# Score masks written into PSUM by ScalarE instead of by mask matmuls, with the queues of all engines in a new order

## What was changed

The two mask matmuls of each tile go. ScalarE writes the fp32 mask into banks 6 and 7 with one activation over both banks (`write_mask`), and the scores of TensorE wait for it and add to what it wrote. One pair of matmuls at the start (`open_banks`) writes both banks once. The products of the small attention branch move from banks 6 and 7 to the ring, under three new keys. The ring's order and the order of the queues of all engines are new (the diff shows TensorE's in full and the others in part). The masks are now kept as fp32, and the casts to bf16 are gone.

```diff
@@ -60,17 +59,19 @@
 END_PARTS = ((0, 2), (2, 4))
 
 RING = (
-    [("y", -2, i) for i in range(0, 4)] + [("t", 0, i) for i in range(2, 4)] + [("p", -1, 0)] + [("xt", 0, 0)] + [("p", -1, 1)]
-    + [("y", -1, i) for i in range(0, 4)] + [("t", 1, i) for i in range(0, 4)] + [("m", 0, i) for i in range(0, 4)]
-    + [("t", 2, 0)] + [("ln", -1, 0)] + [("t", 2, 1)] + [("p", 0, i) for i in range(0, 2)] + [("t", 2, i) for i in range(2, 4)]
-    + [("y", 0, i) for i in range(0, 4)] + [("p", 1, i) for i in range(0, 2)] + [("xn", -1, 0)]
-    + [("y", 1, i) for i in range(0, 2)] + [("gate", -1, i) for i in range(1, 3)] + [("val", -1, 1)] + [("t", 3, 0)]
-    + [("val", -1, 2)] + [("t", 3, i) for i in range(1, 4)] + [("y", 1, i) for i in range(2, 4)]
-    + [("p", 2, i) for i in range(0, 2)] + [("t", 4, i) for i in range(0, 2)]
+    [("y", -2, i) for i in range(0, 4)] + [("t", 0, i) for i in range(1, 3)] + [("lat", 0, 0)] + [("t", 0, 3)]
+    + [("p", -1, i) for i in range(0, 2)] + [("y", -1, i) for i in range(0, 4)] + [("t", 1, i) for i in range(0, 4)]
+    + [("m", 0, i) for i in range(0, 2)] + [("xt", 0, 0)] + [("t", 2, i) for i in range(0, 2)]
+    + [("m", 0, i) for i in range(2, 4)] + [("t", 2, 2)] + [("ln", -1, 0)] + [("p", 0, i) for i in range(0, 2)] + [("t", 2, 3)]
+    + [("y", 0, i) for i in range(0, 2)] + [("ot", 0, 0)] + [("xn", -1, 0)] + [("y", 0, i) for i in range(2, 4)]
+    + [("p", 1, i) for i in range(0, 2)] + [("y", 1, i) for i in range(0, 2)] + [("gate", -1, i) for i in range(1, 3)]
+    + [("val", -1, i) for i in range(1, 3)] + [("t", 3, i) for i in range(0, 4)] + [("ao", 0, 0)]
+    + [("y", 1, i) for i in range(2, 4)] + [("p", 2, i) for i in range(0, 2)] + [("t", 4, 0)]
 )
 RINGS = 3
 assert len(set(RING)) == len(RING)
 TILE_KEYS = ("t", "p", "y")
+ATTENTION_KEYS = ("lat", "ot", "ao")
 UNITS = L * B
 
...
         accT = sbuf("accT", [P, B * T])
         consts = sbuf("consts", [P, P])
         ident = consts[:, :]
-        rowb = sbuf("rowb", [P, 2, P], BF16)
-        maskb = sbuf("maskb", [P, 2 * W], BF16)
+        masks = sbuf("masks", [P, 2, 2 * W])
...
@@ -376,34 +381,44 @@
                 pe.wait_ge(S["xcur_ready"], k.at + 1)
                 if k.v == 1:
                     pe.wait_ge(S["a_loaded"], 7 * 16)
-                scores_read(pe, k.count(0))
-                mm(ps[0:AL, 6, 0:P], wdn_s[:, :], xcur[:, :], start=True, stop=True).then_inc(S["lat_full"], 1)
+                bank, full = ring_take(k, ("lat", 0, 0))
+                mm(bank[0:AL, 0:P], wdn_s[:, :], xcur[:, :], start=True, stop=True).then_inc(S["lat_full"], 1)
 
             def attention_qkv(k):
                 if k.at is None:
                     return
                 pe.wait_ge(S["lat_ready"], k.at + 1)
-                mm(ps[:, 6, P:2 * P], xcur[:, :], wq_s[:, :], start=True, stop=True)
-                mm(ps[:, 6, 2 * P:4 * P], lat[:, :], wup_s[:, :], start=True, stop=True).then_inc(S["a_full"], 1)
+                bank, full = ring_bank(k, ("lat", 0, 0))
+                mm(bank[:, P:2 * P], xcur[:, :], wq_s[:, :], start=True, stop=True)
+                mm(bank[:, 2 * P:4 * P], lat[:, :], wup_s[:, :], start=True, stop=True).then_inc(full, 1)
 
             def heads_to_features(k):
                 if k.at is None:
                     return
                 pe.wait_ge(S["a_o"], k.at + 1)
-                scores_read(pe, k.count(2))
-                tr(ps[:, 6, 0:P], on[:, :], ident).then_inc(S["ot_full"], 1)
+                bank, full = ring_take(k, ("ot", 0, 0))
+                tr(bank[:, 0:P], on[:, :], ident).then_inc(full, 1)
 
             def attention_project(k):
                 if k.at is None:
                     return
-                pe.wait_ge(S["ot_ready"], k.at + 1)
-                pe.wait_ge(S["gate0_read"], k.v)
-                mm(ps[:, 7, 0:P], wout_s[:, :], oT[:, :], start=True, stop=True).then_inc(S["at_full"], 1)
+                ring_emptied(pe, k, "ot", 0, 0)
+                bank, full = ring_take(k, ("ao", 0, 0))
+                mm(bank[:, 0:P], wout_s[:, :], oT[:, :], start=True, stop=True).then_inc(full, 1)
+
+
+            def open_banks():
+
+                pe.wait_ge(S["x_done"], B)
+                pe.wait_ge(S["pool_ready"], 3)
+                for e in range(2):
+                    last = mm(ps[:, 6 + e, :], ident, xsf[:, :], start=True, stop=True)
...
-                    wait(pe, S["sc_used"], k.count(off))
-                    if v == 0 and t == 0:
-                        pe.wait_ge(S["casts"], 1)
-                        pe.wait_ge(S["pool_ready"], 3)
-                        pe.wait_ge(S["x_done"], B)
-                    if t == 0 and k.at is not None:
-                        pe.wait_ge(S["a_bias"], k.at + 1)
-                    if t == 2 and k.at is not None:
-                        pe.wait_ge(S["ot_ready"], k.at + 1)
-                    if t == 3 and k.at is not None:
-                        pe.wait_ge(S["acc_done"], k.at + 1)
-                    if t == 1 and k.unit(-1):
-                        pe.wait_ge(S["x1_ready"], v)
-                    if t == 3 and k.unit(-1):
-                        pe.wait_ge(S["x_done"], v + B)
+                    pe.wait_ge(S["mask_ready"], k.count(off) + 1)
                     ring_emptied(pe, k, "t", off, 0, 1, 2, 3)
-                    for e in range(2):
-                        rows = slice(64 * e, 64 * e + 64)
-                        mm(ps[:, 6 + e, :], rowb[rows, 1 if t == 0 else 0, :], maskb[rows, :].unsqueeze(1).to_broadcast([64, PAIRS, 2 * W]),
-                           start=True, stop=False, skip_group_check=True)
...
             def turn(k):
                 weigh_tokens(k, -2, 0, 2)
+                proj(k, 1, 2, 3)
+                weigh_tokens(k, -2, 2, 4)
+                to_features(k, 0, 1, 2)
                 proj(k, 1, 3, 4)
-                weigh_tokens(k, -2, 2, 4)
+                to_features(k, 0, 2, 3)
                 latent(k)
                 proj(k, 2, 0, 1)
-                to_features(k, 0, 2, 4)
+                to_features(k, 0, 3, 4)
                 attention_qkv(k)
                 probs_to_keys(k, -1, 0, 1)
-                token_major(k, 0)
+                proj(k, 2, 1, 2)
                 probs_to_keys(k, -1, 1, 2)
                 local_scores(k, 0, 0)
                 local_scores(k, 0, 1)
                 weigh_tokens(k, -1, 0, 2)
-                proj(k, 2, 1, 2)
+                proj(k, 2, 2, 3)
                 weigh_tokens(k, -1, 2, 4)
-                proj(k, 2, 2, 3)
-                attention_out(k, 0, 7)
-                to_features(k, 1, 0, 2)
+                to_features(k, 1, 0, 1)
                 proj(k, 2, 3, 4)
-                attention_out(k, 7, 8)
+                to_features(k, 1, 1, 2)
+                attention_out(k, 0, 1)
                 proj(k, 3, 0, 1)
-                attention_out(k, 8, 11)
+                attention_out(k, 1, 10)
                 proj(k, 3, 1, 2)
-                to_features(k, 1, 2, 3)
-                attention_out(k, 11, 16)
-                to_features(k, 1, 3, 4)
+                attention_out(k, 10, 16)
+                to_features(k, 1, 2, 4)
+                proj(k, 3, 2, 3)
                 build_joint(k, 0)
-                proj(k, 3, 2, 3)
-                build_joint(k, 1)
                 proj(k, 3, 3, 4)
+                token_major(k, 0)
+                to_features(k, 2, 0, 1)
                 local_scores(k, 1, 0)
                 local_scores(k, 1, 1)
-                to_features(k, 2, 0, 1)
+                to_features(k, 2, 1, 2)
+                build_joint(k, 1)
+                to_features(k, 2, 2, 3)
                 to_tokens(k)
-                to_features(k, 2, 1, 2)
                 probs_to_keys(k, 0, 0, 2)
-                to_features(k, 2, 2, 3)
+                proj(k, 4, 0, 2)
+                to_features(k, 2, 3, 4)
+                proj(k, 4, 2, 3)
+                weigh_tokens(k, 0, 0, 2)
                 heads_to_features(k)
-                to_features(k, 2, 3, 4)
-                proj(k, 4, 0, 2)
-                weigh_tokens(k, 0, 0, 2)
                 local_scores(k, 2, 0)
+                local_scores(k, 2, 1)
+                normed_to_features(k)
                 weigh_tokens(k, 0, 2, 4)
-                local_scores(k, 2, 1)
+                proj(k, 4, 3, 4)
                 probs_to_keys(k, 1, 0, 2)
-                proj(k, 4, 2, 3)
-                normed_to_features(k)
+                widen(k, "gate", 0)
+                widen(k, "val", 0)
                 weigh_tokens(k, 1, 0, 2)
-                widen(k, "gate", 0)
                 widen(k, "gate", 1)
-                widen(k, "val", 0)
                 widen(k, "gate", 2)
                 widen(k, "val", 1)
-                to_features(k, 3, 0, 1)
-                proj(k, 4, 3, 4)
                 widen(k, "val", 2)
+                to_features(k, 3, 0, 2)
+                narrow(k, 0, 1)
+                to_features(k, 3, 2, 3)
```

(262 more changed lines are left out.)

53 lines of the change are left out of this document (20 added, 33 removed).

## The program it belongs to

```python
def local_attention(q, k, v):              # b, 16 heads, 512 tokens, 64
    w = WINDOW                             # 32
    ...
    bk2, bv2 = (look(bk), look(bv))        # the window before and this one: 64 keys
    ...
    mask = (it < jb) | (it > jb + w) | (jb == -1)
    sim = jnp.einsum('bhwie,bhwje->bhwij', bq, bk2) * QK_SCALE
    sim = jnp.where(mask, -jnp.finfo(sim.dtype).max, sim)
    attn = jax.nn.softmax(sim, -1)
    out = jnp.einsum('bhwij,bhwje->bhwie', attn, bv2)
...
for i in range(DEPTH):                     # 6
    x = attn_layer(shift_tokens(x), Wqkv[i], q_scale[i], k_scale[i], Wo[i]) + x
    x = ffn_layer(shift_tokens(x), ln_g[i], ln_b[i], W1[i], b1[i], W2[i], b2[i]) + x
...
x = x + _L0_attn_ref(xn, ...) + _L0_ffn_ref(xn, ...)
```

## The kernel as it stood

| what | value |
|---|---|
| time, median of 3 runs | 1679.87 us (1674.56 to 1681.74) |
| the profiled execution's own time | 1678.67 us |
| its span in the trace | 1676.9 us |
| mean granted TensorE clock | 0.995 of full |
| POOL busy | 1151.8 us (69%), 542 instructions |
| DMA, mean over the span | 29 GB/s |

### Profiler output for the unedited kernel

The page is one execution under the profiler, slowest core; times in us unless marked ns, Lnnn a source line. Parts: engine busy times, 40 slices in busy tenths (PEclk is TensorE's granted clock), DMA queues, the critical chain, the costliest instruction groups (busy, mean ns, idle before and its releaser), DMA issues.

```text
span 1676.9 us, 46234 instructions
## 1 busy us (share of the span) xinstructions
PE 1620.6 (97%) x19054; PEld 953.0 (57%) x19054; DVE 1503.1 (90%) x3026; ACT 1058.4 (63%) x1845; POOL 1151.8 (69%) x542
## 2 busy tenths in 40 slices
PE   6899999999999999999999999999999999999998
PEld 4555555555555565555555555556555555555556
DVE  8899979999799997999979999898988999889984
ACT  5667657566575575665756766658566576675653
POOL 4687766777667865778748686686765876667770
PEclk9999999999999999999999999999999999999999
DMA  5110110200102111002021010111100101101020
GB/s 137 38 26 2 26 44 12 51 23 18 26 2 54 26 41 26 8 19 51 5 51 39 2 26 6 50 26 40 26 18 10 51 2 26 39 2 26 2 51 26
DMA packets 78673, 48.34 MB, mean 29 GB/s; under 512 B 6240, under 2 KB 73984, under 8 KB 78464
## 3 DMA queue, kind: packets, MB, share of 16 engines
q1 hardware_dynamic: 78464, 45.38, 11.1%
HBM read 19.93 MB, written 1.05 MB: 13 GB/s over the span
## 4 chain that ended last, share of the span: by engine, by line
PE 77%; DVE 16%; issue 3%; POOL 3%; ACT 1%; POOLq 0%; DMA 0%; DVEq 0%; ACTq 0%
PE banks L520 18%; PE banks L416 16%; PE banks L505 9%; PE banks L439 8%; PE banks L572 7%; PE banks L473 6%; PE banks L489 4%; PE banks L584 4%; DVE ss L1266 2%; DVE sm L1302 2%; DVE negm L1292 2%; DVE ms L1259 1%; DVE prob_sum L1312 1%; DVE rot L1256 1%; PE banks L467 1%
## 5 line engine op out<-in xcount | busy, mean ns | idle before, releaser
L1627 POOL TENSOR_TENSOR rot<-rot,ny 128x1024 f32<-128x1024 f32 x191 | 364.2, 1909 | 310.6 <-DVE ny L1092 303.8
L1617 POOL TENSOR_TENSOR rot<-rot,ms 128x1024 f32<-128x1024 f32 x191 | 451.5, 2365 | 18.6 <-DVE ms L1259 18.6
L416 PE MATMUL banks<-wqk,xsa 128*128 128x512 f32 x768 | 401.2, 614 | 5.4 <-DVE ms L1259 3.5
L520 PE MATMUL banks<-yT,mh 128*128 128x512 f32 x736 | 331.9, 594 | 0.0
L886 ACT ACTIVATE yT<-banks 128x512 f32<-128x512 f32 x384 | 215.3, 594 | 144.0 <-PE banks L505 142.1
L841 ACT ACTIVATE sq<-banks 128x512 f32<-128x512 f32 x384 | 225.9, 597 | 118.6 <-PE banks L416 117.6
L1637 POOL TENSOR_TENSOR pn<-sm,rinv 128x1024 f32<-128x1024 f32 x96 | 184.0, 1917 | 127.9 <-DVE rinv L1319 127.7
L1256 DVE TENSOR_TENSOR rot<-banks,tab 128x512 f32<-128x512 f32 x384 | 259.7, 676 | 11.2 <-ACT sq L841 10.7
L1259 DVE TENSOR_TENSOR ms<-banks,tab 128x512 f32<-128x512 f32 x384 | 261.9, 682 | 0.3 <-POOL rot L1617 0.2
L439 PEld LDWEIGHTS banks<-consts,rot 128*128 128x128 f32 x1536 | 180.4, 142 | 120.6 <-issue 81.0
L1266 DVE TENSOR_REDUCE ss<-sq 128x16 f32<-128x1024 f32 x192 | 231.9, 1211 | 17.6 <-ACT sq L841 17.6
(11 more groups left out here) (140 smaller groups left out, 2027.0 us busy)
## 6 DMA issues: line engine op xcount, KB each, us to landing
x_win<-x_tok SPq DMA_DIRECT2D x144, 128.0 KB, 2.5
wqk<-in_wqks SPq DMA_DIRECT2D x24, 256.0 KB, 2.9
wv_s<-in_wvt SPq DMA_DIRECT2D x6, 512.0 KB, 4.4
wo_s<-in_wo SPq DMA_DIRECT2D x6, 512.0 KB, 5.7
x_win<-x_tok SPq DMA_DIRECT2D x48, 64.0 KB, 2.1
x_win<-x_tok SPq DMA_DIRECT2D x48, 48.0 KB, 2.1
w_s<-in_w SPq DMA_DIRECT2D x6, 341.0 KB, 3.1
w_s<-in_w SPq DMA_DIRECT2D x6, 192.0 KB, 3.1
```

The costliest lines, as they stand in the source:

```text
L416: mm(ps[:, (g * 4 + n) % 3, :], xsa[:, c:c + P], wqk[:, n * 512:(n + 1) * 512], start=True, stop=True).then_inc(S["qk_full"], 1)
L520: last = mm(ps[:, 7, :], mh[:, e, p, :], yT[:, e, p, :], start=(n == 0), stop=(n == 2 * PAIRS - 1))
L1617: g.tensor_tensor(rot[:, off % 2, heads, :], rot[:, off % 2, heads, :], ms[:, heads, :], ALU.add).then_inc(S["join_done"], 1)
L1627: g.tensor_tensor(rot[:, off % 2, heads, :], rot[:, off % 2, heads, :], ny[:, off % 2, heads].unsqueeze(2).to_broadcast([P, H, E]), ALU.mu ...
```

## Forecast, written ahead of the run

The prediction took TensorE, 97% busy, as the bound: 1680 us less 38 us of mask matmuls gives 1642 us, plus 5 us of waits on VectorE and the ring makes 1647 us, between 1625 and 1674 us.

## Measured

Run time went up by 6.0%.

The changed kernel takes 1780.41 us (1777.98 to 1782.24) against 1679.28 us for the kernel before: ratio 1.0605, 95% interval 1.0576 to 1.0634. It is 101 us slower.

What follows compares the result with a forecast made beforehand.

Steps and rivals of the forecast that it cites:

- TensorE sets the time: Where the change acts, TensorE was taken as the bound: busy 97% of the span, holding 77% of the chain.
- the 38 us of mask matmuls: On TensorE, removing 192 mask matmuls was to save their busy time, 38.3 us, or 0.40 us per tile.
- idle time stays as it is: Condition on the sum 1680 - 38 = 1642 us: idle time was to stay unchanged.
- A share of 97%: TensorE's busy part of the span in the kernel before, cited as the sign that TensorE bounds it.
- The rest moves only places.: Small attention's products going to the ring banks and all queues being reordered: given no cost of their own in the sum.
- VectorE's 1503 us: VectorE's work in the kernel before; claimed not to shrink, its share rising to 92%.
- 5 us of new waits: Allowance given back for waits on VectorE and on the ring, taking 1642 us to 1647 us.
- ScalarE has room for 102 us more: Mask writes, 96 x 1.06 us, take ScalarE from 1058 to about 1160 us; no new bound if early in its queue.
- The strongest way to slower: Scores wait for copies and mask writes in two tiles of four: 80 us added, about 1722 us; slower overall 0.09.

## Looking back

### Why the prediction was wrong

The prediction was 1647 us, between 1625 and 1674; the kernel took 1780.4 us, 101 us more than before. The main cause is the new order of VectorE's queue. It put four layer norm instructions right behind one reciprocal that releases GpSimd's division, and an inverse-root step behind another, and there they were held up until GpSimd was done. The layer norm's group grew from 32.0 to 108.4 us and the inverse-root step from 18.4 to 47.8 us. With the layer norm's instructions and two inverse-root steps moved ahead of the reciprocals, the layer norm was back (25.7 us) and the kernel took 1723.3 us: 57 of the 101 us. The inverse root gained nothing by it, since its last step, left behind the reciprocal, grew from 18.2 to 44.0 us; so the 57 us are put down to the layer norm. The reverse, the four layer norm instructions moved behind that reciprocal in the kernel before, doubled their group there (to 63.8 us) and cost 43 us (1722.4 us); but it also put a rotation later, for which TensorE then waited 39.4 us instead of 3.5, and the two effects are not separated.

- TensorE sets the time, so the 38 us of mask matmuls come off the time in full. This step failed first, in its condition and in its size. The condition was that idle time stays as it is, and it rose from 56 to 157 us. The size was the 38 us, and TensorE's busy time did not fall at all (1620.6 to 1623.6 us). With the mask matmuls put back into the changed kernel it rose by 18.8 us; with the mask alone taken off TensorE in the order before it fell by 9.8 us. The kernel with them put back took 1775.9 us, not more. A share of 97% said that TensorE was busy in the old order, not that it would be in the new one.
- "The rest moves only places." This is the step that held most of the miss. Reordering was counted as free, and every row of the kernel before was taken to hold at any place in the queue. The durations do not hold: the same TENSOR_SCALAR of 128x128 values took about 0.34 us with GpSimd idle and 1.2 us on average where GpSimd had just been released. The trace of before showed it already in a group that the prediction did not read, the floor on the squared norms, which took 116 ns at least, 179 ns in the median and 1835 ns at most:

```profile
L1277 DVE TENSOR_SCALAR ss<-ss x96: 116/179/1835, 23.0 to 1621.1; 128x32 f32<-128x32 f32 x96
```

At 703.9 us, for one, it took 0.84 us and ended at 704.70, just after a product of GpSimd's that ended at 704.66.

- VectorE's 1503 us were to stay as they are and to cost 5 us of new waits. Its busy time grew to 1582 us with the same instructions. The term was mis-sized by more than ten times: moving the held-up layer norm was worth 57 us.
- ScalarE has room for 102 us more, if the writes stand early enough. Right as far as it went: the write took 1024 ns, 98.3 us in all, and TensorE's waits for it came to about 10 us.
- The strongest way to slower was given as 80 us of waits for those writes, and 1722 us. It was the right mechanism for another order: with the mask alone moved to ScalarE in the order before, the scores waited 57.9 us for it and the kernel took 1716.6 us. That this is close to 1722 is in part luck, since the waits were 58 and not 80 us and the saving on TensorE 10 and not 38 us. In the changed kernel it explains nearly nothing.

The Trainium skill bears on the main cause, in SBUF — State Buffer, section "Who interferes with whom". It says that a VectorE instruction with two SBUF inputs contends with a GpSimd instruction that reads SBUF. It says that a VectorE instruction in a mode that uses two ports, which tensor_scalar can enter, contends with GpSimd too, and that whichever issues first then holds the shared ports for the whole instruction. And it says that tensor_reduce never contends on this chip. The traces agree on which groups changed: the tensor_scalar (412 to 1238 ns on average), the inverse-root step with two SBUF inputs (192 to 498 ns) and the shift of the scores (419 to 800 ns) grew, while the reduce over 1024 values (1211 and 1208 ns) and the products read from PSUM (682 and 680 ns) stayed. They agree on the length too: of four layer norm instructions the first, which began before GpSimd's division, took 0.30 us, the next two 1.93 and 2.38 us beside GpSimd instructions of 1.90 and 2.34 us, and the last 0.34 us. That ports are what is shared no run here shows. That the hold-up depends on the place in VectorE's queue against GpSimd, both moves of the layer norm show (108.4 to 25.7 us, and 32.0 to 63.8 us).

What is left, 44 us with the layer norm cured, is not explained. VectorE's busy time was then that of the kernel before, 1501 us, though the hold-up of the inverse root was still in it, about 26 us of the last step's 44.0, and no run took that away. TensorE still waited 36 us for the transfers to x_win, which hold the input that it weighs with the probabilities; they start later because the transposes that feed them were moved back. With them moved forward by one place, the wait fell by 11.6 us and the time by 6 to 9 us, hardly clear of the noise. A still earlier place, tried with the layer norm still held up, took nearly all of that wait away but brought 53 us of waits on the ring, and 1884.5 us. Some 35 us or more stay open; a wait of 20 us for ScalarE's copies of the keys, which TensorE did not have before, is a candidate that was not tried alone.

### What to carry to other kernels

Before a queue of VectorE is reordered by measured durations, ask of each instruction what GpSimd does at its new place: put instructions that read and write SBUF ahead of the one that releases GpSimd, not behind it, and let reduces or reads of PSUM stand behind. Compare the least, the median and the greatest duration of one form in the trace: a form that ranges from 116 to 1835 ns has no single cost to plan with. And taking work off the busiest engine pays only if what remains still bounds: here taking the mask matmuls off TensorE made the kernel faster in neither order.

### What the runs showed of the hardware

VectorE was held up by GpSimd, as told above. TensorE's clock cost time after some gaps in its work. TensorE alone in the changed kernel, by stretches of 1 us (stretch, length, busy, instructions, granted clock):

```profile
884.00:885.00 1.00, 0.24 (x22) 1.00 0.00 0
885.00:886.00 1.00, 0.00 (x0) 1.00 0.00 0
886.00:887.00 1.00, 0.75 (x25) 1.00 0.00 0
887.00:888.00 1.00, 1.00 (x9) 0.69 0.00 0
888.00:889.00 1.00, 1.00 (x2) 0.50 0.00 0
889.00:890.00 1.00, 1.00 (x4) 0.50 0.00 0
890.00:891.00 1.00, 1.00 (x6) 0.61 0.07 16
891.00:892.00 1.00, 1.00 (x11) 1.00 0.00 0
```

TensorE idled for about 2 us (884.2 to 886.2), within a series of score matmuls and with no wait that the profile names. It had work again from 886.2. Between 887 and 888 the granted clock fell to 0.50, which is 1.2 of 2.4 GHz, and it was back at 1.00 by 891. Two projection matmuls in that stretch took 2.08 us instead of 1.02:

```profile
881.55 1.02 PE L431 MATMUL banks<-wqk,xsa 128*128 128x512 f32 x2
...
887.90 2.08 PE L431 MATMUL banks<-wqk,xsa 128*128 128x512 f32 x2
```

Over the span the mean granted clock was 0.995 before, 0.982 after, 0.990 with the held-up instructions moved and 0.955 in the slowest run. A part of what was taken off TensorE was given back this way, since its busy time counts the slower matmuls in full. An estimate from these clocks: at 0.982 instead of 0.995, up to 1.3% of the span, 23 us, of full-speed work is missing.

A wait on VectorE can cost twice in this way, as idle time of TensorE and as slower matmuls after it. In the changed kernel TensorE waited 2.06 us for the layer norm, until 781.3; from 782 to 784 the granted clock was 0.50, and eight matmuls of the weighted values took 2.09 us, where eight at full clock took 1.14. Not every such wait did this: after one of 1.16 us, until 854.1, the clock stayed at 1.00.
